# Second layer of a four-block transformer kernel: keys ahead of queries, the dispatch turned inside the queries' projection, another bank for the tail scores, and pauses of GpSimd

## What was changed

In the second layer keys are projected ahead of queries. The turning of the routing weights sits between the two halves of the queries' projection, and the low-rank part is added to the keys first. Copies and masks of the keys go image by image, and VectorE scales the second half of the queries. In the first layer the tail queries are laid out ahead of the attention. The tail scores have bank 3 instead of 0, and the transposes of the second group bank 0 instead of 3. GpSimd starts its splits later and pauses inside that of expert 2; ScalarE rounds expert 3's weights. The weight loads are interleaved with those of the layers; fillers are added at four places; the last block's products are reordered, and the end no longer waits for both halves of the output before the first addition.

```diff
@@ -40,7 +40,7 @@
 E1 = NE + 1
 JE = FE // 128
 PIECE = FE // 2
-LATE_SPLIT = 3
+PAUSED = 2
 TXT_AT, IMG_AT = 96, 384
 WARM_UP = 16
 NJ = E1 * JE
@@ -67,8 +67,8 @@
 
 
 SCORE_BANKS = [0, 2, 1]
-TRANSPOSE_BANK = [0, 3, 1]
-TAIL_SCORES, TAIL_T, SPREAD_T, VALUES = 0, 3, 0, 2
+TRANSPOSE_BANK = [0, 0, 1]
+TAIL_SCORES, TAIL_T, SPREAD_T, VALUES = 3, 3, 0, 2
 MEAN_BANKS = [7, 2]
 VALUE_BANKS = [4, 6]
 SPREAD_BANK = [6, 6, 3]
...
+            def raw_in(e):
+
+                sp.dma_start(raw_a[:, e % 2], a["wgu_a"][:, e]).then_inc(ld_raw[e % 2], 16)
+                sp.dma_start(raw_b[:, e % 2], a["wgu_b"][:, e]).then_inc(ld_raw[e % 2], 16)
+                sp.dma_start(raw_d[:, e % 2], a["wdn"][:, e]).then_inc(ld_raw[e % 2], 16)
+
             for l in range(3):
+                if l:
...
-                if e >= 2:
-                    sp.wait_ge(w_split, e - 1)
-                sp.dma_start(raw_a[:, e % 2], a["wgu_a"][:, e]).then_inc(ld_raw[e % 2], 16)
-                sp.dma_start(raw_b[:, e % 2], a["wgu_b"][:, e]).then_inc(ld_raw[e % 2], 16)
-                sp.dma_start(raw_d[:, e % 2], a["wdn"][:, e]).then_inc(ld_raw[e % 2], 16)
+            for e in range(2, E1):
+                sp.wait_ge(w_split, e - 1)
+                raw_in(e)
             sp.wait_ge(out_ready, 1)
...
@@ -369,6 +375,8 @@
                     .then_inc(split_step, 1)
 
                 pool.wait_ge(split_step, 2 * e + 1)
+                if e == PAUSED:
+                    pool.wait_ge(adrep_ready, 1)
                 for n in range(2):
                     for f in pieces:
                         ins = tt(wb[DB:DA, s, n, f], raw_b[DB:DA, r, n, f], wb[DB:DA, s, n, f].bitcast(F32),
@@ -387,11 +395,13 @@
                 cp(da_hi[:, s], raw_d[:, r, :, 0:DA])
                 cp(db[:, s, :, 0], raw_d[:, r, :, DA:D]).then_inc(w_rounded, 1)
 
+            pool.wait_ge(kbd_ready, 1)
             for e in range(SLOTS):
-                if e == LATE_SPLIT:
-                    pool.wait_ge(adrep_ready, 1)
-                rounded(e)
-                pool.wait_ge(w_rounded, e + 1)
+                if e == PAUSED + 1:
+                    pool.wait_ge(w_rounded_gate, 4)
+                else:
+                    rounded(e)
+                    pool.wait_ge(w_rounded, e + 1 if e <= PAUSED else e)
                 rests(e)
 
 
@@ -462,13 +472,19 @@
                 if l == 1:
                     square(l)
                     gate(0)
-                    act.wait_ge(q_done, 2)
+                    e = PAUSED + 1
+                    act.wait_ge(ld_raw[e % 2], 48 * (e // 2 + 1))
+                    for dst, src in ((wa_hi[:, e], raw_a[:, e % 2]), (wb[:, e], raw_b[:, e % 2]),
+                                     (da_hi[:, e], raw_d[:, e % 2, :, 0:DA]),
+                                     (db[:, e, :, 0], raw_d[:, e % 2, :, DA:D])):
+                        copy(dst, src).then_inc(w_rounded_gate, 1)
                     act.wait_ge(disp_done, 1)
                     copy(full(disp_s), ps[:, 7, 32:32 + N]).then_inc(disp_sb, 1)
+                    act.wait_ge(k_done, 3)
+                    for b in range(G):
+                        copy(k[:, :, image(b)], ps[0:R, 2:4, image(b)]).then_inc(k_ready, 1)
                     act.wait_ge(q_done, 3)
-                    nc.scalar.mul(full(q), ps[0:R, 0:2, 0:N], QSCALE[l]).then_inc(q_ready, 1)
-                    act.wait_ge(k_done, 3)
-                    copy(full(k), ps[0:R, 2:4, 0:N]).then_inc(k_ready, 1)
+                    nc.scalar.mul(q[:, 0], ps[0:R, 0, 0:N], QSCALE[l]).then_inc(q_ready, 1)
                 exp_a(l, 0, 0)
                 exp_a(l, 0, 1)
                 exp_a(l, 1, 0)
...
@@ -638,6 +654,13 @@
             dve.wait_ge(img_var, 1)
             rsqrt(ps[0:NI, 7, G:G + 1], EPS, var[0:NI, 0:1], rs[0:NI, 0:1], rt[0:NI, 0:1]).then_inc(img_rs, 1)
 
+            def queries_b(b):
+
+                for c in range(C):
+                    ins = tt(qbd[:, b, c], q[:, c, b * T + 128:(b + 1) * T].unsqueeze(1).to_broadcast([R, HC, TB]),
+                             head_q[:, :].unsqueeze(2).to_broadcast([R, HC, TB]), ALU.mult)
+                ins.then_inc(qbd_ready[b], 1)
+
             def masked_keys(part_of, src, m):
 
                 return ts(part_of(kbd[:, :, m, :]), part_of(src), parity[:, m:m + 1], None, ALU.mult)
@@ -655,6 +678,9 @@
                 ins = masked_keys(img_of_both, ps[0:R, 2:4, 0:N], m)
             ins.then_inc(kbd_ready, 1)
             cp(img_of_both(k), img_of_both(ps[0:R, 2:4, 0:N])).then_inc(k_ready, 1)
+            dve.wait_ge(qt_copied, 1)
+            for b in range(G):
+                queries_b(b)
             nc.vector.memset(coef[:, 0:H], 1.0 - LAMBDA_INIT)
             ts(coef[:, H:2 * H], gm[:, 2:3].to_broadcast([TR, H]), LAMBDA_INIT, -(1.0 - LAMBDA_INIT), ALU.add, ALU.mult)
 
@@ -723,13 +749,6 @@
                 red(nmax_b[:, b, :], ps[0:R, bank(b, TAIL_SCORES), 0:C * T].rearrange("p (c n) -> p c n", c=C), X,
                     ALU.max, negate=True).then_inc(maxb_ready[b], 1)
 
-            def queries_b(b):
-
-                for c in range(C):
-                    ins = tt(qbd[:, b, c], q[:, c, b * T + 128:(b + 1) * T].unsqueeze(1).to_broadcast([R, HC, TB]),
-                             head_q[:, :].unsqueeze(2).to_broadcast([R, HC, TB]), ALU.mult)
-                ins.then_inc(qbd_ready[b], 1)
-
             def transposed_a(l, b, g):
                 dve.wait_ge(t_done[b], NG * l + g + 1)
                 cp(pt[:, b, GH * g:GH * (g + 1), 0:128],
...
@@ -797,19 +816,23 @@
                     ins.then_inc(adrep_ready, 1)
 
                 if l == 1:
-                    dve.wait_ge(k_ready, 2)
-                    for m in range(2):
-                        ins = ts(kbd[:, :, m, :], full(k), parity[:, m:m + 1], None, ALU.mult)
-                    ins.then_inc(kbd_ready, 1)
-                    values_out(l, 0)
+                    for b in range(G):
+                        dve.wait_ge(k_ready, 2 + b)
+                        for m in range(2):
+                            ins = ts(kbd[:, :, m, image(b)], k[:, :, image(b)], parity[:, m:m + 1], None, ALU.mult)
+                        ins.then_inc(kbd_ready, 1)
+                        if b == 0:
+                            dve.wait_ge(q_done, 3)
+                            ts(q[:, 1], ps[0:R, 1, 0:N], QSCALE[l], None, ALU.mult).then_inc(q1_ready, 1)
                 maxima_a(l, 0, 0)
-                if l == 0:
-                    values_out(l, 0)
+                values_out(l, 0)
                 maxima_a(l, 0, 1)
                 values_out(l, 1)
-                dve.wait_ge(q_ready, l + 1)
-                for b in range(G):
-                    queries_b(b)
+                if l == 1:
+                    dve.wait_ge(q_ready, 2)
+                    dve.wait_ge(q1_ready, 1)
+                    for b in range(G):
+                        queries_b(b)
                 maxima_a(l, 1, 0)
                 maxima_a(l, 1, 1)
                 transposed_a(l, 0, 0)
...
@@ -895,17 +918,12 @@
 
                 e, i, up_bank = j // JE, j % 4, 2 * (j % 2) + 1
                 dve.wait_ge(silu_done, j + 1)
-                dve.wait_ge(up_done, j + 1)
-                if e == 0:
-                    tt(u_hid[:, i], s_hid[:, i], ps[:, up_bank, 0:N], ALU.mult).then_inc(up_used, 1)
-                    dve.wait_ge(up_used, j + 1)
-                    dve.sem_inc(hid_ready, 1)
-                else:
-                    tt(t_hid[:, i], s_hid[:, i], ps[:, up_bank, 0:N], ALU.mult).then_inc(up_used, 1)
+                if e:
                     if j % JE == 0:
                         dve.wait_ge(comb_done, e)
-                    dve.wait_ge(up_used, j + 1)
-                    tt(u_hid[:, i], t_hid[:, i], ps[:, 4 + e % 2, 0:N], ALU.mult).then_inc(hid_ready, 1)
+                    step(tt(t_hid[:, i], s_hid[:, i], ps[:, 4 + e % 2, 0:N], ALU.mult))
+                dve.wait_ge(up_done, j + 1)
+                tt(u_hid[:, i], (t_hid if e else s_hid)[:, i], ps[:, up_bank, 0:N], ALU.mult).then_inc(up_used, 1)
 
             def rest(j):
                 dve.wait_ge(hidhi_ready, j + 1)
@@ -946,8 +964,9 @@
                     if 0 <= j - first - 1 < JE:
                         weight_rests(e, j - first - 1)
             rest(NJ - 1)
+            dve.wait_ge(b_done, 1)
+            tt(o_ab[0:DB, 1], ps[0:DB, 7, 0:N], h3[0:DB, 1], ALU.add).then_inc(b_half, 1)
             dve.wait_ge(down_done, NJ)
-            tt(o_ab[0:DB, 1], ps[0:DB, 7, 0:N], h3[0:DB, 1], ALU.add).then_inc(b_half, 1)
             tt(o_ab[:, 0], ps[:, 6, 0:N], h3[:, 0], ALU.add).then_inc(out_ready, 1)
             dve.wait_ge(b_half, 1)
 
@@ -1037,7 +1056,7 @@
             pe.wait_ge(img_rs, 1)
             tr(ps[0:R, 7, IMG_AT:IMG_AT + NI], rs[0:NI, 0:1].to_broadcast([NI, R]), ident[0:NI, 0:NI])\
                 .then_inc(img_spread, 1)
-            keep_clock(2, 5)
+            keep_clock(3, 5)
             pe.wait_ge(y_ready, 2)
```

(57 more changed lines are left out.)

## The program it belongs to

```python
h = tokens(x)                                   # 16 image tokens, then 128 text tokens: T = 144, D = 192
h = concatenate([h, txt], axis=1)
h = h + causal_attention(layernorm(h))          # first layer, 12 heads of 16
# second layer: attention whose q, k, v have a routed low-rank part
xf = layernorm(h)
probs = softmax(xf @ W_gate.T + b_gate); w, idx = top_k(probs, 2)
a_down = einsum('td,nrd->tnr', xf, A)           # 8 experts of rank 16
dispatch = zeros(t, 8).at[rows, idx].add(w)
qkv = xf @ W_qkv.T + b_qkv + 2 * einsum('tno,tn->to', einsum('tnr,nor->tno', a_down, B_lora), dispatch)
h = h + softmax(q k^T / 4) v @ W_proj.T + b_proj
# third block: attention over heads, two softmaxes subtracted
h = h + differential_head_attention(layernorm(h))
# fourth: a shared expert and 8 routed ones (top 2), SwiGLU with F = 384
h = h + swiglu_shared(xf) + sum_e comb[:, e] * swiglu_e(xf)
```

## Baseline

| | |
|---|---|
| median of 3 runs | 212.8 us (211.83 to 212.84) |
| profiled execution | 212.37 us, its slowest core's span 210.6 us |
| spans of the cores | 205.4 to 210.6 us |
| PE / DVE / ACT / POOL busy | 93% / 67% / 34% / 22% of the span |
| chain that ended last | PE 65%, DVE 22%, DMA 6% |
| ScalarE's cast of 128x288 (L533) | 427 ns |

### Profiler output for the unedited kernel

One profiled execution on the slowest core, in us unless ns is written; L12 is line 12 of the kernel. 1 busy time (PEld: TensorE's weight loads), 2 busy tenths in 40 slices (PEclk: granted clock), 3 DMA queues, 4 the chain that ended last, 5 costly groups with the idle time before them and its releaser, 6 DMA issues.

```text
span 210.6 us, 3767 instructions; the slowest of 8 cores (205.4 to 210.6 us)
## 1 busy us (share of the span) xinstructions
PE 195.7 (93%) x1409; PEld 154.9 (74%) x1409; DVE 141.1 (67%) x366; ACT 72.1 (34%) x237; POOL 47.2 (22%) x101
## 2 busy tenths in 40 slices
PE   7788999998999899789999998999999999999992
PEld 2454666676775565556767898875899999999991
DVE  0866534738445546885547999935686997898563
ACT  2211332664110025782104001012536663764330
POOL 4000008999940089960000000000000000000000
PEclk9999965558999999999999999999999999999998
DMA  5999993061432000605000000000000056000001
GB/s 144 277 321 247 220 298 136 5 205 26 184 118 87 0 3 0 205 17 193 0 0 3 0 0 3 0 0 3 0 0 3 10 199 205 3 0 0 3 0 42
DMA packets 7591, 16.64 MB, mean 79 GB/s; under 512 B 1524, under 2 KB 2740, under 8 KB 7574
## 3 DMA queue, kind: packets, MB, share of 16 engines
q1 hardware_dynamic: 7158, 16.22, 25.4%
q10 hardware_dynamic: 416, 0.20, 0.5%
HBM read 16.19 MB, written 0.22 MB: 78 GB/s over the span
## 4 chain that ended last, share of the span: by engine, by line
PE 65%; DVE 22%; DMA 6%; SPq 2%; issue 2%; ACT 1%; DVEq 0%; ACTq 0%
DMA work<-in_wtok 6%; PE ps L964 6%; PE ps L1123 4%; DVE work L292 4%; PE ps L1361 3%; PE ps L1365 3%; PE ps L1364 3%; PE ps L1108 3%; PE ps L1363 3%; DVE work L310 3%; PE ps L1362 3%; PE ps L1144 2%; PE ps L1183 2%; PE ps L1018 2%; PE ps L1258 2%; PE ps L1376 2%
## 5 line engine op out<-in xcount | busy, mean ns | idle before, releaser
L964 PE MATMUL ps<-filler 128*128 128x512 bf16 x95 | 26.1, 397 | 1.5 <-POOL ones_d L353 1.3
L440 ACT ACTIVATE work<-ps,nmax 128x128 f32<-128x128 f32 (+1 forms) x48 | 18.4, 526 | 16.5 <-DVE nmax L717 16.5
L527 ACT ACTIVATE work<-ps 128x288 f32<-128x288 f32 x27 | 11.0, 412 | 24.3 <-PE ps L1365 24.3
L964 PEld LDWEIGHTS ps<-filler 128*128 128x128 bf16 x95 | 9.2, 103 | 11.5 <-issue 3.7
L1361 PE MATMUL ps<-y_hi,wa_hi 128*128 128x288 f32 x54 | 16.6, 307 | 0.4 <-DVE work L900 0.4
L1365 PE MATMUL ps<-y_lo,wb 128*128 128x288 f32 x54 | 15.9, 295 | 0.0
L904 DVE TENSOR_TENSOR work<-work,ps 128x288 f32<-128x288 f32 x24 | 10.8, 452 | 7.6 <-PE ps L1365 7.3
L1364 PE MATMUL ps<-y_hi,wb 128*128 128x288 f32 x54 | 15.9, 294 | 0.0
L1363 PE MATMUL ps<-y_hi,wa_lo 128*128 128x288 f32 x54 | 15.9, 294 | 0.0
L1362 PE MATMUL ps<-y_lo,wa_hi 128*128 128x288 f32 x54 | 15.9, 294 | 0.0
L385 POOL CAST wa_hi<-raw_a 128x384 fp32r<-128x384 f32 x10 | 5.1, 509 | 44.5 <-DMA raw_d<-in_wdn 29.7
(11 more groups left out here) (265 smaller groups left out, 467.4 us busy)
## 6 DMA issues: line engine op xcount, KB each, us to landing
raw_a<-in_wgu_a SPq DMA_DIRECT2D x9, 384.0 KB, 3.1
raw_b<-in_wgu_b SPq DMA_DIRECT2D x9, 384.0 KB, 3.8
work<-in_wtok SPq DMA_DIRECT2D x5, 576.0 KB, 10.2
raw_d<-in_wdn SPq DMA_DIRECT2D x9, 288.0 KB, 4.2
w_qkv<-in_w_qkv SPq DMA_DIRECT2D x3, 432.0 KB, 11.0
work<-in_tok_x SPq DMA_DIRECT2D x1, 480.0 KB, 3.3
w_out<-in_w_out SPq DMA_DIRECT2D x2, 144.0 KB, 10.7
lora_b<-in_lora_b SPq DMA_DIRECT2D x1, 288.0 KB
```

The source lines that it names most:

```text
L440: ins = fn(pa[:, b, hh // HC, 0:KEYS[l], hh % HC], src, ACT.Exp, bias=nmax[:, b, hh:hh + 1], accum_out=total[:, b, hh:hh + 1])
L964: mm(ps[:, bk, :], full(filler), filler[:, :].unsqueeze(1).to_broadcast([128, 4, 128]), start=True, stop=True)
```

## Expected

It took the second layer to be bound by one serial hand-over between engines, not one engine. Its terms, 0.95 + 1.7 - 0.3 + 0.6 + 0.4 + 0.5, sum to about 3.9 us, giving 208.9 us, range 206.2 to 211.4.

## Measured

The kernel now needs 3.3% less time.

The changed kernel took 205.8 us (median; runs from 204.07 to 206.5) against 212.82 us beside it, a ratio of 0.9673 with a 95% interval from 0.9592 to 0.9754: 7.0 us faster. A second series, beside runs of its own of the kernel before, gave 205.82 against 213.47 us, 0.9655 (0.9604 to 0.9707). The forecast was 208.9 us with a range from 206.2 to 211.4; the side was right, the size was not. In some runs a core or two show a lower clock than usual and the time is some per cent longer; the ratios leave such runs out, so that a ratio need not be that of the two medians.

A forecast was written before the change was run, and what follows sets the result against it.

The forecast's parts named there:

- The terms of the chain: All forecast gains except the clock's: 0.95 us, 1.7 less 0.3, 0.6 and 0.4.
- The routing weights turned earlier: Second layer: a quarter of the projections moved behind the turning brings dispatch and product about 0.95 us earlier.
- Keys first, one image at a time: Second layer, product to masks: 2.5 instead of 4.2 us, saving 1.7; later VectorE work may give back 0.3.
- Tail queries moved ahead in the first layer: First layer: 1.75 us of tail queries leave the maxima's stretch; counted 0.6 us, as first scores wait for VectorE.
- The tail scores' bank, less contention with GpSimd and the split end: Tail scores' own bank, shorter contention with GpSimd and the split end of the kernel: about 0.4 us together.
- Rarer low-clock stretches: More fillers ahead of the first attention make low-clock stretches rarer: 0.5 of the 5.2 us between cores 5 and 7.
- ScalarE's roundings fit ahead of the dispatch copy: ScalarE's four roundings, at most 3.1 us, should just fit between the gate and the dispatch copy.
- The way to a slower time: A new TensorE gap gives the slowest core a second low-clock stretch, up to 5.2 us: about 214.5 us; slower 0.06.

## Looking back

### Why the prediction had the side right and the size wrong

Measured were 205.8 us for a forecast of 208.9: the gain was 7.0 us and not 3.9, and the time fell 0.4 us below the range. **The main cause of the measured gain is two effects that had to come together. The chain became 4.5 us shorter, 1.9 of them in the second layer's norm, which GpSimd no longer disturbs; and the slowest core no longer has a stretch at TensorE's low level of 1.2 GHz, which leaves the other 2.5 us or so.** The 4.5 us are read on cores with the full clock: from the first projections to the end 185.0 us before, 180.5 after. The 2.5 us are the difference of the two numbers and no measurement of their own. That neither effect does it alone is measured: with GpSimd's new schedule put alone into the old kernel the time was 0.998 of before, and with the added fillers taken out of the changed kernel it was 0.981 instead of 0.967.

Two terms of the forecast failed, both far too small: 0.4 us for the bank, GpSimd and the end together, where the norm alone gave 1.9, and 0.5 us for the clock, where some 2.5 came. The terms of the chain added up to 3.35 us against 4.5 measured; that they came so close is luck in part, as the hand-over to the second attention was forecast 1.0 us too large.

- *The routing weights turned earlier, 0.95 us.* Right. From the gate's logits to the turning of the routing weights took 5.96 us and now takes 5.03.
- *Keys first, one image at a time, 1.7 us less 0.3 given back.* Mis-sized. The stage from the dispatch to the first scores of the second attention went from 6.12 to 5.22 us, 0.9, and the second attention behind it gave back 0.4 to 0.5 on most cores. The forecast halved the masks' time with their columns. On the changed kernel the two masks of 288 columns took 1.30 us, as the two of 576 before (1.29); GpSimd runs a subtraction at that moment. With the old schedule of GpSimd put back, which starts with casts there, they took 0.89 us, still not the half, and the stage 4.8; but the second attention behind it took 22.6 us instead of 22.0 to 22.2, so the two stages together were no shorter for it. That schedule, core 3:

```profile
68.05 0.51 POOL L387 CAST wb<-raw_b 128x384 fp32r<-128x384 f32 x1
68.86 0.89 DVE L807 TENSOR_SCALAR work<-k,const 96x288 f32<-96x288 f32 x2 [1.32 <-ACT k L470]
```

  and the changed kernel at the same place, core 2:

```profile
66.71 2.30 POOL L382 TENSOR_TENSOR wb<-raw_b,wb 64x192 fp32r<-64x192 f32 x4 [13.03 <-DVE adrep L815]
67.87 1.30 DVE L822 TENSOR_SCALAR work<-k,const 96x288 f32<-96x288 f32 x2 [1.32 <-ACT k L485]
```

- *Tail queries moved ahead in the first layer, 0.6 us.* Nearly right: putting them and the bank back alone made the first attention 1.0 us longer. The working was not: its 1.75 us is what the tail queries take in the second layer, in the first they took 1.67 on core 7 and 2.16 on core 5; and the wait of the first scores that it allowed for did not come, as from the first projections to them took 7.08 us on most cores with the fillers taken out, as before.
- *The tail scores' bank, less contention with GpSimd and the split end, 0.4 us together.* This step failed. The norm alone was 1.87 us shorter (10.80 to 8.93), and the last block with its end 0.7. Against that the first attention was 0.8 to 1.5 us longer than with the old schedule of GpSimd put back into the changed kernel. The forecast gave no working for the 0.4 and left out where the contention bites: on nine dependent VectorE instructions of three columns, each 0.16 us alone and up to 0.52 beside GpSimd. That it is GpSimd is shown on one kernel: of the eight cores before, the two on which GpSimd had finished ahead of the norm took 8.93 us for it, the others 10.03 to 11.02.
- *Rarer low-clock stretches, 0.5 us.* This step failed too, by some 2 us, the largest miss. The forecast counted a tenth of the 5.2 us between the slowest core and the fastest. In fact six of eight cores had such a stretch, four in the first attention and two behind the norm's wait, and the time is that of the slowest core: with either kind left, another core sets it. The slowest core itself had its norm at the short length already, and a first attention of 30.39 us where the changed kernel takes 22.3. With the new schedule alone in the old kernel the time was 0.998 of before, although every norm took 8.93 us, since three cores took 29 to 30 us in the first attention. With the added fillers taken out of the changed kernel it was 0.981, and with the old schedule put back into it 0.986, against 0.967 whole. The schedule and two fillers together in the old kernel gave 0.985. The effects don't add up as terms of a sum.
- *ScalarE's roundings fit ahead of the dispatch copy.* Right: they took 2.2 us of the 3.1 allowed, and ScalarE had been idle for 1.49 us when the copy began.

The way to a slower time, a new stretch at the low level, did not occur: the first attention, the norm and the routing had the full-clock lengths on all eight cores of both profiled runs.

What stays open: why the clock falls on one core and not on another. All 24 cores profiled without the two fillers around the first projections had the wait of 0.36 us ahead of the first scores; five lost the clock behind it, none of the 40 with the fillers did. And the later stretch in the first attention: it came on four of those 24 cores and on one of the 40, with the schedule and the two fillers in the old kernel; it did not come on the 8 profiled cores with the tail queries put back, where a wait of 0.86 us was there again. Which of the other parts (the filler ahead of the tail product, the shorter order) keeps it away was not tried alone. The 0.7 us of the last block weren't divided between its reordered products and its end either.

### What to carry to other kernels

Look at every core's stages, not only at the slowest core's chain: a stage that is long on most cores (the norm here, 10.80 us) and short on the slowest (8.93) is hidden by that core's other trouble, and the two have to be mended together before the time moves. Keep GpSimd's two-input work off the chains of tiny VectorE instructions, and off the moment in which masks or copies are on the path. A filler belongs into the short waits (0.36 us for ScalarE here) ahead of a long stretch of TensorE work, where one fall of the clock costs 6 to 7 us.

### What the runs showed of the hardware that was not expected

- VectorE instructions on 96x3 elements took 0.16 us alone and 0.33 to 0.58 us beside GpSimd's subtractions, so a chain of nine went from 1.7 to 3.6 us.
- The same masks of 288 columns took 1.30 us for two beside one of GpSimd's subtractions (L382) and 0.89 beside its casts.
- The granted clock fell on single cores at the same place of the same program, on others not. Where it fell behind the first scores, it then stayed at 1.2 GHz for 17 to 20 us although TensorE was recorded as busy nearly all the time (on core 5 of the kernel before 5.00 of 5.00 us in each stretch from 30 to 45 us).
